# Cross-attention: six head pairs in the first part of the way by memory, two in the second; the second turned row and the attention output's halves placed earlier

## The edit

The first part of the way by memory holds six head pairs instead of three, and its store waits for two scaled bursts instead of one. In the turning step the second turned row is copied before the first burst's exponentials on ScalarE and before the first block transpose on VectorE; the residual and the third row follow it, and the first scaling moves behind the fourth row. In the crossing steps with t < 3 VectorE makes the low halves of the attention output before it scales the third burst, and ScalarE makes the high halves before the third burst's exponentials where t is 1 or 2. In the step with t = 1 the remaining keys' transpose moves behind a block of queries.

```diff
--- before.py
+++ after.py
@@ -1491,7 +1491,7 @@
     NB = NG // B
     probs_dram = nc.dram_tensor("main_probs", (PS, P, 2 * P), F32, kind="Internal").ap()
     moved = pt[:, 4:4 + H2, :].rearrange("p s t -> p (s t)")
-    PARTS = ((0, 3), (3, PS))
+    PARTS = ((0, 6), (6, PS))
 
     def crossing(n):
 
@@ -1594,7 +1594,7 @@
                     need(sp, s["x_turned"], G * i + k + 1)
                     sp.dma_start(xn[:, k, :], x1_tiles[:, G * (i + 2) + k, :]).then_inc(s[f"x_loaded{k}"], 16)
             if crossing(n + 1):
-                need(sp, s["s_scaled"], NS * n + 1)
+                need(sp, s["s_scaled"], NS * n + 2)
                 store_probs(n + 1, 0)
                 need(sp, s["o_done"], n + 1)
                 load_blocks(n + 1, 0)
@@ -1854,16 +1854,15 @@
                 route_exp(i - 1)
             if turning:
                 xt_copy(i + 1, 0)
+                xt_copy(i + 1, 1)
             if tiled(n + 1):
                 expo(n + 1, 0)
-            if crossing(n):
+            if turning:
+                xt_copy(i + 1, 2)
+            if crossing(n) and not (t == 1 and i):
                 pt_copy(n, 0)
-            if turning:
-                xt_copy(i + 1, 1)
             if tiled(n):
                 pt_copy(n, 2)
-            if turning:
-                xt_copy(i + 1, 2)
             if tiled(n):
                 pt_copy(n, 3)
             if turning:
@@ -1874,6 +1873,7 @@
                 expo(n + 1, 1)
             if t == 1 and i and querying:
                 q_copy(i + 1, 1)
+                pt_copy(n, 0)
             if not deferred(i, t) and not turning and tiled(n - 1):
                 w_copy(n - 1)
             if tiled(n - 2):
@@ -1888,13 +1888,18 @@
                 q_copy(i + 1, 2 * t)
             if quartered(n - 2):
                 keep_parts(n - 2)
-            if tiled(n + 1):
+            early = 0 < t < 3 and n > 1
+            if tiled(n + 1) and not early:
                 expo(n + 1, 2)
             if tiled(n):
                 ot_copy(n, 0)
+                if early:
+                    ot_copy(n, 1)
+            if tiled(n + 1) and early:
+                expo(n + 1, 2)
             if deferred(i, t) and tiled(n - 1):
                 w_copy(n - 1)
-            if tiled(n):
+            if tiled(n) and not early:
                 ot_copy(n, 1)
             if turning:
                 q_copy(i + 1, 0)
@@ -2325,12 +2332,12 @@
                 route_gates(i - 1)
             if t == 3 and there(i - 1):
                 route_slots(i - 1)
-            if tiled(n + 1):
+            if turning:
+                add_residual(n - 2)
+                xt_copy(i + 1, 2)
+            if tiled(n + 1) and not turning:
                 scale(n + 1, 0)
-            if turning:
-                xt_copy(i + 1, 1)
-                xt_copy(i + 1, 2)
-            if (t == 0 or t == 1 and i or n in (2, NT - 1)) and tiled(n - 2):
+            if (t == 1 and i or n in (2, NT - 1)) and tiled(n - 2):
                 add_residual(n - 2)
             if n == 2:
                 x_stats(0, 1)
@@ -2343,6 +2350,7 @@
                 x_norm(0, 1)
             if turning:
                 xt_copy(i + 1, 3)
+                scale(n + 1, 0)
                 cross(n, 1)
                 need(dve, s["x2_made"], n - 1)
                 norm_stats("y", n - 1, row(n - 2), EPS1)
@@ -2376,6 +2384,9 @@
                 add_residual(n - 1)
             if t and there(i + 2):
                 x_norm(i, t)
+            if crossing(n) and t < 3:
+                ot_copy(n, 0)
+                ot_copy(n, 1)
             if tiled(n + 1):
                 scale(n + 1, 2)
             if n == NT - 1:
@@ -2386,15 +2397,13 @@
                 ot_copy(n, 0)
                 ot_copy(n, 1)
                 return
-            if tiled(n):
+            if t == 3:
                 ot_copy(n, 0)
-            if not deferred(i, t) and tiled(n):
-                ot_copy(n, 1)
             if t == 2 and there(i - 1):
                 read_counts(i - 1)
             if tiled(n - 2):
                 logits(n - 2)
-            if deferred(i, t) and tiled(n):
+            if t == 3:
                 ot_copy(n, 1)
             if deferred(i, t) and tiled(n - 1) and i < NG - 2 or turning:
                 w_stats(n - 1)
@@ -2665,6 +2674,7 @@
                     output(n - 1, 6, 8)
             if asked and t == 1 and i:
                 queries(i + 1, 1)
+                turn_p(n, 0)
             if now:
                 turn_p(n, 4)
             if shown:
```

## What the kernel has to compute

```python
x = x + attn(layernorm(x), ...)             # 2 x 2048 rows of 512, sparse self-attention
x = x + xattn(layernorm(x), ctx_2048, ...)  # ctx: 2 x 154 x 1024
x = x + ffn(layernorm(x), ...)              # 8 experts, top 1, 512 slots each

def xattn(x, context, Wq, Wkv, null_kv, Wout, ln_scale, ln_bias):
    q = split_heads(x @ Wq) * 64 ** -0.5
    k, v = split(context @ Wkv)             # a null key and value are put in front
    attn = softmax(q @ k.T)                 # 128 x 155 for each head and tile
    out = (attn @ v).reshape(b, n, 1024) @ Wout
    return layernorm(out) * ln_scale + ln_bias
```

## Where the time went without the edit

| what | value |
|---|---|
| median of 3 runs | 1269.94 us |
| profiled execution, its own time | 1273.5 us |
| profiled execution, span | 1271.8 us |
| granted TensorE clock, mean | 0.996 |
| TensorE matmul busy | 1227.1 us (96%) |
| VectorE busy | 973.5 us (77%) |
| ScalarE busy | 633.6 us (50%) |
| GpSimd busy | 401.7 us (32%) |
| the chain that ended last, by engine | PE 67%, DVE 18%, DMA 6%, ACT 5%, issue 3% |
| 604 to 724 us, six steps: busy PE, DVE, ACT | 116.58, 105.19, 63.34 us |

### Profiler output for the unedited kernel

How to read it: one execution, slowest core, us unless ns; L and a number is a source line. 1 busy time by engine, 2 the same in 40 slices (tenths; PEclk the granted TensorE clock), 3 DMA queues, 4 the chain that set the end, 5 groups by cost and what they waited for, 6 DMA issues and landing times.

```text
span 1271.8 us, 31121 instructions
## 1 busy us (share of the span) xinstructions
PE 1227.1 (96%) x11916; PEld 981.7 (77%) x11916; DVE 973.5 (77%) x1957; ACT 633.6 (50%) x1814; POOL 401.7 (32%) x477
## 2 busy tenths in 40 slices
PE   9999999999999999999999999999999999999998
PEld 8988677777777777777877778777788876778886
DVE  6649778888786777988888888888887885755563
ACT  4446433443333654546545465455555644555552
POOL 3213444454532111212132121321212231555353
PEclk9999999999999999999999999999999999999999
DMA  8542144444323354747547475575656015554620
GB/s 266 173 140 67 61 159 144 160 157 138 113 88 116 125 118 104 211 111 209 142 138 198 119 206 141 144 189 126 171 144 196 18 60 183 200 169 155 205 84 23
DMA packets 213681, 180.37 MB, mean 142 GB/s; under 512 B 128089, under 2 KB 164977, under 8 KB 213538
## 3 DMA queue, kind: packets, MB, share of 16 engines
q1 hardware_dynamic: 205218, 154.81, 42.4%
q0 software_dynamic: 8320, 23.62, 5.3%
HBM read 111.50 MB, written 70.39 MB: 143 GB/s over the span
## 4 chain that ended last, share of the span: by engine, by line
PE 67%; DVE 18%; DMA 6%; ACT 5%; issue 3%; SPq 1%; POOL 0%; DVEq 0%; POOLq 0%; ACTq 0%
PE bank L71 17%; PE bank L73 15%; PE bank L72 15%; PE bank L2446 4%; PE bank L2474 3%; DVE b_prob L1936 2%; DVE b_neg_top L1925 2%; PE bank L2430 2%; DMA main_probs<-b_prob 2%; PE bank L1306 2%; ACT b_prob L1704 2%; DVE b_pt L1945 2%; PE bank L1276 1%; PE bank L2461 1%; DMA raw<-in_L_xattn_Wkv_dram 1%
## 5 line engine op out<-in xcount | busy, mean ns | idle before, releaser
L1704 ACT ACTIVATE b_prob<-bank,b_neg_top 128x155 f32<-128x155 f32 x496 | 187.7, 414 | 160.3 <-DVE b_neg_top L1925 160.3
L71 PE MATMUL bank<-turned_h,big_h 128*128 128x512 f32 x320 | 130.0, 406 | 3.5 <-ACT wide L1711 2.0
L73 PE MATMUL bank<-turned_h,big_l 128*128 128x512 f32 x320 | 125.3, 392 | 0.0
L72 PE MATMUL bank<-turned_l,big_h 128*128 128x512 f32 x320 | 124.8, 390 | 0.0
L1925 DVE TENSOR_REDUCE b_neg_top<-bank 128x6 f32<-128x930 f32 (+1 forms) x93 | 91.9, 1012 | 33.1 <-PE bank L2446 33.0
L71 PE MATMUL bank<-b_wo_h,b_ot_h 128*128 128x512 f32 x256 | 109.0, 426 | 7.9 <-DVE b_ot_l L1963 5.7
L1704 ACT ACTIVATION_READ_ACCUMULATOR b_prob<-bank,b_neg_top 128x1 f32 x496 | 107.0, 216 | 0.0
L73 PE MATMUL bank<-b_wo_h,b_ot_l 128*128 128x512 f32 x256 | 101.3, 396 | 0.0
L1936 DVE TENSOR_TENSOR b_prob<-b_prob,b_recip 128x930 f32<-128x930 f32 (+1 forms) x93 | 98.1, 1055 | 3.2
L72 PE MATMUL bank<-b_wo_l,b_ot_h 128*128 128x512 f32 x256 | 100.5, 392 | 0.0
L1639 POOL TENSOR_TENSOR b_y_rstd<-b_var,minus_half 128x1 f32<-128x1 f32 x32 | 21.5, 670 | 209.2 <-DVE b_var L1915 209.1
(11 more groups left out here) (362 smaller groups left out, 3293.1 us busy)
## 6 DMA issues: line engine op xcount, KB each, us to landing
b_pt<-main_probs SPq DMA_DIRECT2D x108, 160.0 KB, 3.7
wide<-in_L_ffn_W_dram SPq DMA_DIRECT2D x16, 1024.0 KB, 5.6
main_probs<-b_prob SPq DMA_DIRECT2D x54, 256.0 KB, 2.5
b_pt<-main_probs SPq DMA_DIRECT2D x108, 96.0 KB, 2.4
main_probs<-b_prob SPq DMA_DIRECT2D x27, 384.0 KB, 3.1
slot_rows<-empty_row SPq DMA_DIRECT2D x8, 1032.0 KB, 5.6
a_xr<-in_x_dram SPq DMA_DIRECT2D x32, 256.0 KB, 2.9
x_scratch<-a_xr SPq DMA_DIRECT2D x32, 256.0 KB, 2.4
```

What stands on the lines that cost most here:

```text
L71: pe.matmul(out, lh, rh, start=first, stop=False)
L72: pe.matmul(out, lh, rl, start=False, stop=False)
L73: return pe.matmul(out, ll, rh, start=False, stop=last)
L1704: last = act.activation(prob[:, n % 2, j, h:h + 2 * L2 - 1:2], burst_banks(n, b)[:, h, o:o + L2], ACT.Exp, bias=neg_top[:, n % 2, h, j:j + 1],
```

## A guess before measuring

The prediction took TensorE to bound the kernel in the cross-attention, with only the few waits between matmuls to win. 6 + 4 - 1.5 = 8.5 us, so 1270 - 8.5 = 1261.5 us, between 1257 and 1268.5 us.

## On the chip

Slower: a run takes 1.7% more time than it did.

The changed kernel takes 1289.78 us (median of 4 runs, 1287.9 to 1299.45), the kernel before beside it 1270.03 us: a ratio of 1.017, with a 95% interval of 1.0125 to 1.0214. The change makes the kernel slower by 1.7%.

What follows compares the result with a forecast made beforehand.

Steps and rivals of the forecast that it cites:

- copying the second turned row earlier: Cross-attention, transposes of the next normalised x: 6 us won of 7.6, as turning y soon waits for the fourth row's copy.
- making the low halves of the attention output earlier: Output projection: low parts ready about 1 us sooner, winning 4 us of the 5.7 us TensorE waits.
- the landing time of the larger load: Way through memory: loads of 192 KB, carrying six pairs, estimated to land in 4.4 us.
- the six pairs delay the first transpose: After the turning step, the later start and larger loads delay the first block transpose by 2 to 3 us.
- VectorE's waits mostly change places: VectorE at the block transposes: the first is delayed, the second part comes early; 1.5 us taken back.
- The wait ahead of the second part: VectorE before the second part's transpose at 696.75 us: the wait of 1.31 us goes.
- The way that was named against it: Late pairs stall VectorE in every crossing tile, delaying values: 0.5 us in 27 tiles, 13.5 us, 1275 us; slower: chance 0.10.

## Looking back

### Why the prediction was wrong

**The main cause.** The first part of six head pairs lands after VectorE has reached its block transpose in the step behind a turning step. VectorE works its list in order; in one such step it stands still there for 3.55 us, and the residual addition behind the transpose comes late. TensorE needs that addition for `turn_y`, the transposes of the sum's rows, and waits for it 19.1 us in seven waits; behind one of them, of 3.39 us, its granted clock was 0.57 over 4 us. With the first transpose moved behind the first scaling, the residual and the norms, and with nothing changed in the transfers, the kernel took 1254.1 us instead of 1289.78 us. With three pairs in the first part, stored behind one scaled burst as before, and the rest of the change kept it took 1254.38 us; with the six pairs alone in the kernel before it took 1303.54 us. So the six pairs cost about 35 us, and the new order of the copies gains about 15. Of the 35, the later start of the store alone is about 5 us (1258.98 us with three pairs stored behind two bursts), which the scatter of the runs does not keep apart from nothing.

**How the 35 us are made up.** Between the profiled spans of the changed kernel and of that with the late transpose lie 35.5 us (1286.9 - 1251.4). TensorE stood idle 54.4 us of the one (1286.9 - 1232.5 busy) and 30.4 us of the other (1251.4 - 1221.0), 24.0 us apart, and was busy 11.5 us longer with the same 11916 matmuls. The idle part goes with its waits for VectorE in the cross-attention, for the residual, the low parts and the transposes: 30.2 us in the one (19.1 + 5.4 + 2.9 + 2.8) and 5.2 us in the other (2.7 + 1.7 + 0.8). The busy part goes with the clock: withheld were 14.2 us in the one ((1 - 0.989) x 1286.9) and 1.3 us in the other, an estimate from the mean granted clocks of some 13 us.

**What was right.** The prediction counted 6 us for copying the second turned row earlier and 4 us for making the low halves of the attention output earlier, 10 us in all; the new order alone gained 14.5 us. TensorE's wait of 7.6 us for the second row went, and in the changed kernel 2.9 us of it came back at the turning of y, as the prediction said in kind. The early halves cut the wait for them from 5.7 us to 1.7 us in the kernel with the late transpose, and to 3.5 us with the new order alone, 2.9 us of it in one step where they were not moved. A wait of 2.0 us in six for ScalarE's copies of the queries, which the prediction did not count, is gone as well; the rest of the 14.5 us is not assigned to a wait. It also had the landing time of the larger load right: an estimate of 4.4 us for 192 KB, measured 4.3.

**The step that failed.** The prediction said that the six pairs delay the first transpose by 2 to 3 us after the turning step, that "VectorE's waits mostly change places", and took 1.5 us for it; this term measured about 35 us. In the step with the wait of 3.55 us the transpose came 3.8 us later, seen from the end of the values, than in the kernel before, and VectorE's idle time for the transfers did not change places but grew from 7.0 to 25.4 us. The wait ahead of the second part, 1.31 us in one step before, did go, but the two waits are not worth the same: that ahead of the second part stood behind the residual, that ahead of the first stands in front of it. The prediction looked at the values alone, which need the transposes some us later; it did not go through the list behind the transpose for what else TensorE reads. And it priced no clock behind a wait of TensorE.

**The way that was named against it.** It said that VectorE stands still in all 27 tiles whose probabilities go by memory, that the delay reaches the values, and that the kernel takes 1275 us. That VectorE stands still was right. But it does so mainly once in a group, 25.4 us in 12 waits, and the delay reached `turn_y` through the residual; TensorE waited for the block transposes only once, 2.8 us. When the residual alone was moved ahead of the transpose, the kernel still took 1284.64 us, with 16.3 us of waits for the low halves of the attention output: here the late VectorE held up what it owed next. With the scaling and the norms moved ahead as well, that wait was 1.7 us.

### What to carry to other kernels

Ahead of an operation that waits for a transfer, go through the engine's list behind it, and ask of each operation there when another engine reads it; the reader of the transferred data may be the last to suffer. Put what is ready ahead of the wait: here the same late transfer cost 35 us in front of a scaling, a residual and the norms (1289.78 us) and nothing measurable behind them (1254.10 us, where three pairs took 1254.38). Judge a group of waits by where each stands, not by their sum: with three pairs stored behind two bursts, 21.1 us of VectorE's waits for transfers, nearly all ahead of the second part, went with 1258.98 us; with six pairs 25.4 us, ahead of the first part, went with 1289.78 us.

### What the hardware showed unexpectedly

The same multiplication of 930 elements on VectorE, the scaling of a burst's probabilities, took 1.13 us in most places and up to 2.86 us in others. In the changed kernel it started at 608.96 us and took 1.69 us; the timeline of GpSimd there (start, us, line, operation, tiles, count) has an addition under way:

```profile
...
608.38 1.28 POOL L1644 TENSOR_TENSOR rows<-rows,lnb_b 128x512 f32<-128x512 f32 x1
```

It ends at 609.66 us, 0.99 us before the multiplication does: as if VectorE had only then begun. With the new order and three pairs a multiplication from 577.66 us took 2.86 us; GpSimd's addition ended there at 579.52 us, 1.00 us before it, and a wait of TensorE of 2.9 us follows some us later. The Trainium skill, page "SBUF — State Buffer", section "SBUF: two separate sides", says that a VectorE operation with two inputs from SBUF and a GpSimd operation that reads SBUF lock each other out for a whole instruction, whichever starts first; the trace agrees in the first place. In the second the multiplication's record starts 0.60 us before the addition's, so it would agree only if GpSimd's instructions right ahead of the addition already held VectorE off, and no run here moved GpSimd's work to test it. It is not the main cause: the multiplication that the first part's store waits for took 1.69 us in the kernel with the late transpose as well (from 597.77 us). The mean of these multiplications was 1179 ns in the kernel before, 1366 in the changed one and 1186 in that with the late transpose.
